# Decoder layer on eight cores: banded self attention with one set of scores, exponentiated with queries on partitions and then turned

**Profiler page.** One profiled execution on the slowest core, in us unless ns is written; L12 is line 12 of the kernel. 1 busy time (PEld: TensorE's weight loads), 2 busy tenths in 40 slices (PEclk: granted clock), 3 DMA queues, 4 the chain that ended last, 5 costly groups with the idle time before them and its releaser, 6 DMA issues.

```text
span 67.0 us, 2581 instructions; the slowest of 8 cores (65.5 to 67.0 us)
## 1 busy us (share of the span) xinstructions
PE 59.6 (89%) x1020; PEld 37.7 (56%) x1020; DVE 47.6 (71%) x149; ACT 44.8 (67%) x94; POOL 36.8 (55%) x83
## 2 busy tenths in 40 slices
PE   1999959999999999999999999989999846999930
PEld 0344527775665656886887877765745311447510
DVE  2231599938730958559859979989999999949540
ACT  5705720885357474889999699789797377898420
POOL 4078389949999953636632602873881737800000
PEclk9999999999999999999999999999999999559999
DMA  0938981255101454000000000000000000000121
GB/s 0 151 82 245 315 270 42 79 72 69 14 10 33 94 68 54 10 5 0 0 15 0 0 10 0 0 10 0 0 0 10 0 0 0 0 0 0 39 78 39
DMA packets 2955, 3.04 MB, mean 45 GB/s; under 512 B 256, under 2 KB 2688, under 8 KB 2944
## 3 DMA queue, kind: packets, MB, share of 16 engines
q1 hardware_dynamic: 2944, 2.89, 19.5%
HBM read 1.84 MB, written 0.26 MB: 31 GB/s over the span
## 4 chain that ended last, share of the span: by engine, by line
PE 55%; DVE 24%; DMA 9%; issue 3%; POOL 3%; SPq 1%; ACT 1%; DVEq 0%
DMA x_in<-in_x 9%; DVE c_neg L1003 7%; PE bank_pv L790 7%; PE bank_p L758 6%; PE bank_pv L813 4%; PE bank_p L713 4%; PE bank_p L679 3%; PE bank_a L868 2%; PE bank_a L901 2%; PE bank_p L728 2%; PE bank_c L758 2%; PE bank_p L699 2%; POOL f_rstd L477 2%; PE bank_b L858 2%; PE bank_b L802 2%
## 5 line engine op out<-in xcount | busy, mean ns | idle before, releaser
L813 PE MATMUL bank_pv<-zeros 128*128 128x512 bf16 x30 | 11.4, 484 | 1.4 <-DVE zeros L926 1.4
L1003 DVE TENSOR_REDUCE c_neg<-bank_p 128x4 bf16<-128x512 f32 x16 | 10.5, 685 | 0.1
L576 ACT ACTIVATE c_exp<-bank_p 128x512 f32<-128x512 f32 x16 | 8.9, 596 | 0.1
L576 ACT ACTIVATE s_exp<-bank_p 128x512 f32<-128x512 f32 x11 | 6.4, 599 | 3.1 <-PE bank_p L758 3.1
L996 DVE TENSOR_REDUCE s_neg<-bank_p 128x8 bf16<-128x512 f32 x8 | 5.2, 686 | 2.1 <-PE bank_p L679 2.0
L813 PEld LDWEIGHTS bank_pv<-zeros 128*128 128x128 bf16 x30 | 3.5, 121 | 4.8 <-issue 2.7
L758 PE MATMUL bank_p<-ident_b,c_neg 128*128 128x128 bf16 x64 | 6.1, 220 | 0.0
L679 PE MATMUL bank_p<-s_km,s_q 32*32 32x256 f32 x96 | 5.4, 383 | 0.0
L713 PE MATMUL bank_p<-s_qm,s_k 32*32 32x256 f32 (+1 forms) x88 | 5.1, 354 | 0.0
L790 PE MATMUL bank_pv<-c_exp,c_v 128*18 128x128 f32 x128 | 5.1, 276 | 0.1
L448 POOL TENSOR_TENSOR c_rstd<-c_var,minus_half 128x1 f32<-128x1 f32 x4 | 2.2, 560 | 5.1 <-DVE c_var L957 5.1
(11 more groups left out here) (158 smaller groups left out, 164.1 us busy)
## 6 DMA issues: line engine op xcount, KB each, us to landing
w<-in_w_second SPq DMA_DIRECT2D x1, 832.0 KB, 7.8
c_k<-c_kparts SPq DMA_DIRECT2D x12, 64.0 KB
c_kT<-in_ctx_t SPq DMA_DIRECT2D x1, 256.0 KB, 6.1
c_kn<-in_ctx_k SPq DMA_DIRECT2D x1, 256.0 KB, 8.1
out<-y_out SPq DMA_DIRECT2D x4, 64.0 KB, 1.6
w<-in_w_first SPq DMA_DIRECT2D x1, 193.0 KB, 4.5
x_in<-in_x SPq DMA_DIRECT2D x1, 192.0 KB, 5.7
x_in<-in_x SPq DMA_DIRECT2D x1, 64.0 KB, 2.0
```

Source lines behind the costliest of these rows:

```text
L576: nc.scalar.activation(exp[:, g % 2, i, :], bank[name][:], ACT.Exp, scale=SCALE)\
L813: mm(bank["pv"][:], zeros[:, 0:128], zeros[:], start=True, stop=True, skip_group_check=True)
L1003: V.tensor_reduce(c_neg[:, g, i * HPC:(i + 1) * HPC], bank[name][:].rearrange("p (j k) -> p j k", j=HPC), AX.X, ALU.max, negate=True).then ...
```

**Old kernel.**

| | before |
|---|---|
| measured, 2 executions | 68.55 and 72.88 us (median 70.72) |
| profiled execution | 68.76 us, its span 67.0 us |
| spans of the 8 cores | 65.5 to 67.0 us |
| TensorE matmul (PE) busy | 59.6 us, 89%, 1020 instructions |
| TensorE weight load (PEld) busy | 37.7 us, 56% |
| VectorE (DVE) busy | 47.6 us, 71%, 149 instructions |
| ScalarE (ACT) busy | 44.8 us, 67%, 94 instructions |
| GpSimd (POOL) busy | 36.8 us, 55%, 83 instructions |
| zero matmuls (`warm`) within PE | 11.4 us, 30 instructions |

**Reference program.**

```python
def _L0_attn_ref(x, gamma, beta, W_qkv, W_out):       # WINDOW = 32, H = 16, hd = 8
    residual = x
    mu = jnp.mean(x, axis=-1, keepdims=True)
    var = jnp.var(x, axis=-1, keepdims=True)
    xn = (x - mu) * jax.lax.rsqrt(var + EPS) * gamma + beta
    qkv = jnp.einsum('bsd,ed->bse', xn, W_qkv)
    qkv = qkv.reshape(B, S, 3, H, hd)
    q, k, v = (qkv[:, :, 0], qkv[:, :, 1], qkv[:, :, 2])
    scores = jnp.einsum('bqhd,bkhd->bhqk', q, k) * scale
    row = jnp.arange(S)[:, None]
    col = jnp.arange(S)[None, :]
    mask = (col <= row) & (col >= row - WINDOW)
    scores = jnp.where(mask[None, None], scores, -jnp.inf)
    attn = jax.nn.softmax(scores, axis=-1)
    out = jnp.einsum('bhqk,bkhd->bqhd', attn, v).reshape(B, S, D)
    out = jnp.einsum('bsd,ed->bse', out, W_out)
    return out + residual
...
x = x + _L0_attn_ref(_layernorm(x, axis=-1), L0_attn_gamma, L0_attn_beta, L0_attn_W_qkv, L0_attn_W_out)
x = x + _L0_xattn_ref(_layernorm(x, axis=-1), ctx_1024, ctx_1024)
x = x + _L0_ffn_ref(_layernorm(x, axis=-1), L0_ffn_w_gate, L0_ffn_w_up, L0_ffn_w_down)
```

**Change tried.** Self attention's scores are computed once, with queries on partitions and the band of 64 keys on the free axis. The maxima are subtracted in those same banks by one 512-column matmul for each bank, and the exponentials are taken there (two of 512 columns an item, not four). Eight 128x128 float32 transposes an item turn them (`sT`), ScalarE copies the turned tiles to SBUF (`stake`), and the value product runs with the turned tile as the stationary operand, 32 matmuls an item with 18 moving columns each, so that tokens come out on partitions and the turn `sOT` is gone. The values are therefore projected for three overlapping spans of 64 keys, even heads on the lower and odd heads on the upper half of the partitions, and copied for each item in two halves; VectorE clears their buffer at the start. The masked queries (`qm`) are no longer made. The first block of queries reads 64 keys, as the others do, under a mask of its own. The order list is new, with 19 and 10 `warm` steps where there were 19 and 11.

```diff
+SPANS = NB - 1
+BAND = 2 * HPC * NEAR
...
-const.0 warm.0 sstats.0 warm.0.1 warm.0.2 fill.0 spow.0 warm.0.3 warm.0.4 warm.0.5 warm.0.6 sbase.0 warm.0.7
...
+const.0 sstats.0 warm.0 warm.0.1 spow.0 fill.0.3 warm.0.2 aconst.0 warm.0.3 z.0 const.0.1 warm.0.4 warm.0.5 warm.0.6
+warm.0.7 hmask.0 zT.0 xn.0 warm.0.8 kp.0 qp.0 const.0.2 km.0 qc.0 sbase.0 sstats.1 spow.1 aconst.0.1 warm.0.9
+sbase.0.1 v.0 s1m.0 s1.0 s1.0.1 warm.0.10 z.1 warm.0.11 zT.1 vtake.0 warm.0.12 warm.0.13 warm.0.14 smax.0 xn.1
+smax.0.1 sneg.0 sneg.0.1 kp.1 wsum.0 v.1 qp.1 wcross.0 vtake.0.1 sexp.0 kc.1 sexp.0.1 qc.1 vtake.1 sT.0 km.1 s1m.1
+fill.0.2 s1.1 stake.0 s1.1.1 ctx.0 wmean.0 vtake.1.1 km.2 ctx.0.1 sT.0.1 smax.1.1 v.2 smax.1 stake.0.1 sbase.0.2
+sneg.1.1 spv.0 vtake.2 spv.0.1 snorm.0 sneg.1 ctx.0.2 sexp.1.1 sexp.1 sT.1.1 warm.0.15 sOn.0 s1m.2 sonT.0 stake.1.1
...
-    if step == "s2m":
-        return [SELF_BANKS[(CH * item + i) % len(SELF_BANKS)]]
+    if step == "sT":
+        return [f"p2{i}"]
     if step == "c2":
         return ["p20", "p21"]
-    if step in ("spv", "cpv"):
+    if step == "spv":
+        return ["b"] if i == 0 else []
+    if step == "cpv":
         return ["pv"] if i == 0 else []
     return LAST_FILLS.get((item, step), FILLS.get(step, []))
...
-        s_qm = sb("s_qm", [128, B, HPC, S])
         s_km = sb("s_km", [128, B, HPC, S])
-        s_v = sb("s_v", [128, B, H, PAIR])
+        s_v = sb("s_v", [128, B, SPANS, H // 2, PAIR])
         s_neg = sb("s_neg", [128, B, H], BF16)
-        s_exp = sb("s_exp", [128, 2, CH, HPC * S])
-        s_oT = sb("s_oT", [128, B, CH // 2 * S])
+        s_exp = sb("s_exp", [128, B, 2, BAND])
+        s_pT = sb("s_pT", [128, B, 2, BAND])
...
-            def masked_queries(g, i):
-                if g == 0:
-                    return
-                pool.wait_ge(*projected("a", "qp", GROUP_OF[g]))
-                G.tensor_tensor(s_qm[:, g], by_heads(s_q[:, g * S:(g + 1) * S]), masks, ALU.mult).then_inc(qm_next, 1)
...
-                    act.wait_ge(zeros_set, 2)
-                    nc.scalar.copy(s_v[:].rearrange("p b h c -> p (b h) c")[:, :, VALUES:PAIR],
-                                   zeros[:, 0:VALUES].unsqueeze(1).to_broadcast([128, B * H, VALUES]))\
-                        .then_inc(sv_zero, 1)
...
-            def v_take(p, i):
-                act.wait_ge(filled["c"], nth("c", "v", 0, p) + 1)
-                nc.scalar.copy(s_v[:, items_of(p), :, 0:HD].rearrange("p t h d -> p (t h) d"),
-                               bank["c"][:, 0:len(each_of(p)) * D].rearrange("p (a d) -> p a d", d=HD))\
-                    .then_inc(taken["c"], 1)
+            def v_take(g, odd):
+
+                act.wait_ge(filled["c"], nth("c", "v", 0, g) + 1)
+                if g == 0:
+                    act.wait_ge(sv_set, 3)
+                rows = slice(odd * HALF, (odd + 1) * HALF)
+                nc.scalar.copy(s_v[rows, g, :, :, odd * VALUES:odd * VALUES + HD].rearrange("p w t d -> p (w t) d"),
+                               bank["c"][rows, 0:SPANS * HALF].rearrange("p (a d) -> p a d", d=HD))\
+                    .then_inc(taken["c"] if odd else sv_even, 1)
...
-            def exps(a, exp):
-                def step(g, i):
-                    name = second_bank(a, g, i)
-                    act.wait_ge(filled[name], second_fill(a, g, i) + 1)
-                    wait(act, used[a], 2 * (g - 2) + i // 2 + 1)
-                    nc.scalar.activation(exp[:, g % 2, i, :], bank[name][:], ACT.Exp, scale=SCALE)\
-                        .then_inc(taken[name], 1)
-                return step
-
-            def take_products(a, oT):
-                def step(g, i):
-                    act.wait_ge(used[a], 2 * (g + 1))
-                    nc.scalar.copy(oT[:, g, :], bank["pv"][:, 0:CH // 2 * S]).then_inc(taken["pv"], 1)
-                return step
+            def self_exps(g, i):
+                act.wait_ge(s_lessened[i], g + 1)
+                nc.scalar.activation(s_exp[:, g, i, :], bank[f"p1{i}"][:], ACT.Exp, scale=SCALE)\
+                    .then_inc(taken[f"p1{i}"], 1)
+
+            def self_take(g, i):
+                act.wait_ge(filled[f"p2{i}"], nth(f"p2{i}", "sT", i, g) + 1)
+                nc.scalar.copy(s_pT[:, g, i, :], bank[f"p2{i}"][:]).then_inc(taken[f"p2{i}"], 1)
...
+            def first_key(b):
+                return max(b - 1, 0) * WINDOW
...
-                        queries = s_q[group(r), g * S + b * WINDOW:g * S + (b + 1) * WINDOW]
-                        if b:
-                            last = mm(columns[block_(b)], queries,
-                                      s_km[group(r), g, :, (b - 1) * WINDOW:(b + 1) * WINDOW],
-                                      start=False, stop=True, skip_group_check=True)
-                        else:
-                            last = mm(columns[block_(b), :, WINDOW:NEAR], queries, s_km[group(r), g, :, 0:WINDOW],
-                                      start=False, stop=True, skip_group_check=True)
+                        last = mm(columns[block_(b)], s_q[group(r), g * S + b * WINDOW:g * S + (b + 1) * WINDOW],
+                                  s_km[group(r), g, :, first_key(b):first_key(b) + NEAR],
+                                  start=False, stop=False, skip_group_check=True)
...
-            def unseen_queries(g, r):
-
-                name = bank_of("s2m", g, r)
-                free(name, "s2m", r, g)
-                if g == 0:
-                    pe.wait_ge(ident_b_set, 1)
-                    pe.wait_ge(strip_set, CH - 1)
-                for b in range(NB):
-                    first = STRIP_ZERO - b * WINDOW
-                    mm(bank[name][block_(b), :], ident_b[group(r), group(r)],
-                       strip[group(r), first:first + S].unsqueeze(1).to_broadcast([ROWS, HPC, S]),
-                       start=True, stop=False, skip_group_check=True)
-
-            def near_keys(g, r):
-
-                pe.wait_ge(*projected("b", "kp", GROUP_OF[g]))
-                if g == 0:
-                    pe.wait_ge(*projected("a", "qp", 0))
-                else:
-                    pe.wait_ge(qm_next, g)
-                columns = bank[bank_of("s2m", g, r)][:].rearrange("p (c q) -> p c q", c=HPC)
-                for b in range(NB):
-                    first, end = b * WINDOW, min((b + 2) * WINDOW, S)
-                    mm(columns[block_(b), :, first:end], s_k[group(r), g * S + first:g * S + first + WINDOW],
-                       s_qm[group(r), g, :, first:end], start=False, stop=False, skip_group_check=True)
+            def less_self_maxima(g, i):
+
+                pe.wait_ge(s_maxed[i], g + 1)
+                mm(bank[f"p1{i}"][:], ident_b[:],
+                   s_neg[:, g, i * 2 * HPC:(i + 1) * 2 * HPC].unsqueeze(2).to_broadcast([128, 2 * HPC, NEAR]),
+                   start=False, stop=True, skip_group_check=True).then_inc(s_lessened[i], 1)
+
+            def self_turn(g, i):
+
+                free(f"p2{i}", "sT", i, g)
+                pe.wait_ge(taken[f"p1{i}"], nth(f"p1{i}", "s1m", 0, g) + 1)
+                for t in range(HPC):
+                    at = slice(t * 2 * NEAR, (t + 1) * 2 * NEAR)
+                    last = tr(bank[f"p2{i}"][:, at], s_exp[:, g, i, at], ident[:])
+                last.then_inc(filled[f"p2{i}"], 1)
+
+            def self_products(g, i):
+
+                if i == 0:
+                    free("b", "spv", 0, g)
+
+                pe.wait_ge(taken[f"p2{i}"], nth(f"p2{i}", "sT", i, g) + 1)
+                for t in range(HPC):
+                    pair = i * HPC + t
+                    for b in range(NB):
+                        first = t * 2 * NEAR + b * WINDOW
+                        last = mm(bank["b"][block_(b), pair * VC:pair * VC + PAIR],
+                                  s_pT[:, g, i, first:first + WINDOW], s_v[:, g, first_key(b) // WINDOW, pair, :],
+                                  start=True, stop=True, skip_group_check=True)
+                if i:
+                    last.then_inc(filled["b"], 1)
...
-            def less_maxima(a, neg):
-
-                def step(g, i):
-                    name = second_bank(a, g, i)
-                    if a == "s":
-                        first = f"p1{i // 2}"
-                        pe.wait_ge(taken[first], nth(first, "s1m", 0, g) + 1)
-                        heads = range(i * HPC, (i + 1) * HPC)
-                    else:
-                        first = f"p1{i % 2}"
-                        pe.wait_ge(taken[first], nth(first, "c1", i // 2, g) + 1)
-                        heads = HEADS[i]
-                    for j, h in enumerate(heads):
-                        n = h if a == "s" else i * HPC + j
-                        last = mm(bank[name][:, j * S:(j + 1) * S], neg[:, g, n:n + 1].to_broadcast([128, S]),
-                                  ident_b[:], start=False, stop=True, skip_group_check=True)
-                    last.then_inc(filled[name], 1)
-                return step
...
```

(137 more changed lines are left out.)

121 lines of the change are left out of this document (46 added, 75 removed).

**Estimate beforehand.** The prediction took TensorE to bound self attention: 10.3 us removed, 5.1 and 0.4 added, about 4.8 us shorter, 3.7 of it at the end. From 68.76 us it forecast 65.0 us, range 62.8 to 67.6.

**Outcome.** Slower: a run takes 5.8% more time than it did.

The changed kernel takes 72.53 us (median of 11 executions, 71.77 to 76.28), the kernel before 69.55 us (10 executions, 68.1 to 72.88). The ratio is 1.058, 95% interval 1.053 to 1.064: it is slower by 5.8%, where 5.5% faster was forecast. The ratio leaves out the disturbed executions, such as those of 72.88 and 76.28 us, and is therefore not the quotient of the two medians.

A forecast was written before the change was run, and what follows sets the result against it.

The forecast's parts named there:

- VectorE's clearing of the values: Start of the kernel: clearing the values' buffer fits into the wait for the input, so it adds no time.
- The second masks and scores: TensorE, self attention, four items: removing the masks saves about 3.5 us and the scores 4.0 us.
- the 4.8 us for four: Self attention: TensorE's net shortening over the four items, about 4.8 us.
- The transposes: TensorE, self attention: 32 added float32 transposes of the exponentials, four taking 0.64 us, cost 5.1 us.
- The value product: TensorE, self attention: keeps 32 matmuls an item, its 1.00 us taken as unchanged.
- the danger named as the strongest way to a slower kernel: 128 value products at 60 ns, not 31 (3.8 us more), plus TensorE waiting on ScalarE's copy: 69.0 us; slower 0.07.
- the eight wide subtractions: TensorE, self attention: 8 wide matmuls at 0.22 us replace 16 groups of 0.22 us, saving 1.8 us.
- the value projection: TensorE: the narrower projection of the values adds about 0.4 us.
- The chain stood on TensorE from 9 to 38 us: Self attention, about 9 to 38 us: instructions taken from TensorE shorten the kernel until another engine fills up.
- this hop: Self attention: the additional ScalarE copy leaves TensorE waiting, named only within the way to 69.0 us.
- VectorE and ScalarE would give back part of TensorE's gain: Later work: VectorE has less time for its late work, so 3.7 of 4.8 us arrive at the end.

**Why the forecast of a faster kernel was wrong.**

**The main cause: TensorE's clock came up late.** The forecast held that VectorE's clearing of the values fits into the wait for the input, and it put the new order of the start, with fewer zero matmuls, at nothing. That step failed. VectorE waited for the input from 1.31 to 2.66 us; the three clearings last from 1.62 to 3.71 us. They delay the first statistics from 2.66 to 3.74 us, and with one zero matmul fewer in front TensorE stands idle for 0.70 us ahead of its first transpose; a few gaps more follow, as of the zero matmuls in the first 10 us ten are left of sixteen. On six of eight cores of the profiled execution TensorE then stays at 1.2 GHz until about 16 us: three zero matmuls at 13.79 us take 1.49 us, on the two early cores 0.81 us. The early cores end at 66.0 and 66.3 us and the late ones at 70.0 to 70.7 us, and the slowest core is what is timed. Which cores are late changes from one execution to the next, but each has at least one that ends at 70 us or later. Two opposite runs show it. With six zero matmuls put back, and nothing else, all cores ended within 66.1 to 66.8 us and the kernel took 69.05 us, ratio 1.009 (1.004 to 1.015) in place of 1.058. And the kernel before with a scratch tile of the same size cleared first and six early zero matmuls left out took 71.94 us, ratio 1.048 (1.041 to 1.055); there three cores rose late and five rose early and fell again. So about 4.8 to 4.9 of the 5.8 points are the opening's. With the clearing moved back instead and no zero matmul added, the ratio was 1.020 (1.011 to 1.029), so 3.8 points go with the delay and its gap; the added zero matmuls shortened that gap too (to 0.27 us on most cores), so the two parts can't be told apart further.

The granted clock of the late cores reads 1.00 in those stretches; the level shows only in the durations. The Trainium skill, "TensorE: Matmul & The Clock Gate", Part 1, states that a monitor sets one of two clock levels by how busy TensorE has been, and that its phase is not reset when a kernel starts. This case fits that: eight cores with identical starts up to 5.66 us split into two that are up and six that are not. The same part calls the ramp less than 1% of a typical kernel's span; here the late rise costs 4.4 of 70.7 us (6%), and the measurement decides.

**The matmuls taken out were overpriced.** The second masks and scores were put at 7.5 us, by adding pieces of 0.2 to 0.25 us over 32 groups. The kernel before without these 128 matmuls has TensorE busy for 29.57 us between 8 and 40 us in place of 31.95, 2.4 us less; over the whole execution the difference was 2.8 and 3.9 us on the two cores compared. That is a third to a half of the price. The small matmuls use 32x32 parts of the array, and those of the second scores ran beside those of the first in other row groups (on core 3 of the kernel before, pieces of both lie between 20.3 and 20.8 us), so that a piece of the chain was not time which leaves with it. The added terms, by the chain of waits of the changed kernel's core 3, one item:

```profile
15.21 0.34 PE bank_p L648 x8
15.55 0.54 PE bank_p L670 x16
...
16.13 0.66 PE bank_p L670 x16
16.80 0.59 PE bank_p L691 x4
17.39 0.50 PE bank_c L815 x12
17.89 0.32 PE bank_p L681
18.21 0.67 PE bank_b L704 x50
18.88 0.32 PE bank_p L681
...
19.96 0.34 PE bank_p L648 x8
...
24.69 0.34 PE bank_p L648 x8
```

From one item's first mask to the next it is 4.75 and 4.73 us. In the kernel before, core 3:

```profile
14.09 0.34 PE bank_p L656 x8
...
16.07 1.00 PE bank_pv L790 x32
...
19.05 0.34 PE bank_p L656 x8
...
23.56 0.34 PE bank_p L656 x8
```

That is 4.96 and 4.51 us: 9.5 us for two items in both kernels, where 2.4 us less were forecast (half of the 4.8 us for four). The transposes were priced a little high (0.59 and 0.44, so 1.03 us an item, for a forecast 1.3). The value product even fell from 1.00 to 0.67 us, so the danger named as the strongest way to a slower kernel, small products at 60 ns, didn't come. But the eight wide subtractions are 0.22 to 0.32 us each on this chain, 2.05 us together and not 1.76, the scores with queries on partitions, now with 64 keys for every block, take 1.02 to 1.21 us an item, where their pieces add up to 0.98 for one item before and the forecast had no term, and the value projection is 0.50 us an item (2.0 us in all, against some 0.9 in the kernel before: 1.1 more, not 0.4).

**Less work on TensorE didn't bring the end forward by as much.** The chain stood on TensorE from 9 to 38 us, and the forecast took this for a bound that moves with TensorE's work. The kernel before without the second masks and scores took 68.53 us, ratio 1.004 (0.999 to 1.009), although TensorE had 2.4 us or more less to do. Its chain went over to GpSimd's maskings. The cores with a mean clock of 0.99 or more did end 0.9 us earlier (median 64.75 us in place of 65.65), but in each execution one or two others, whose clocks averaged 0.966 to 0.974, ended at 66.6 to 66.9 us. Three of the maskings on that chain, of 1.0 us each, prepared queries only for the matmuls that were left out, so this run doesn't show what a kernel without them could reach.

In the changed kernel with the six zero matmuls put back, the transposes were cut down to one matmul for each bank. It took 71.31 us, and with the keys' transfers started earlier as well 69.53 us. A part of both times belongs to the test: it puts a memset of 0.52 us on GpSimd ahead of TensorE's first transpose, and two of the eight cores then rose late. But the cores with an early clock show no gain either. With the earlier transfers, six cores ended at 66.5 to 67.0 us without the transposes, with a first transpose 0.4 us later, and all eight at 65.9 to 66.5 us with them.

The first cross maxima on VectorE start between 29.3 and 31.3 us in the kernel before and in the changed one with the zero matmuls put back, on all eight cores of each, and the cores end 35 to 37 us later. In order: before (core 3, ends at 65.5 us), after (core 3, 66.0 us), and after with the zero matmuls, earlier keys and no transposes (core 4, 66.5 us), from the timelines of VectorE:

```profile
29.26 1.28 DVE L1003 TENSOR_REDUCE c_neg<-bank_p 128x4 bf16<-128x512 f32 x2
```

```profile
30.49 1.29 DVE L978 TENSOR_REDUCE c_neg<-bank_p 128x4 bf16<-128x512 f32 x2 [0.48 <-PE bank_p L723]
```

```profile
30.45 1.28 DVE L979 TENSOR_REDUCE c_neg<-bank_p 128x4 bf16<-128x512 f32 x2
```

From the end of the first item's value product to these maxima it is 12.2 us before (17.07 to 29.26) and 11.6 us after (18.88 to 30.49). Without the transposes, hand-offs between VectorE, ScalarE, GpSimd and TensorE lead there. The path ahead of it became longer. The first value product starts at 16.07 us before and at 18.21 us after, both on core 3. Half of that is there at the first exponential already, which starts at 11.55 and 12.62 us; the other 1.07 us lie between the exponential and the product, where the transposes and the additional ScalarE copy now stand. TensorE hardly waits there, it works on the next item; what grew is the way of the first item. The forecast looked at this hop only as possible idle time of TensorE and put it at nothing in its sum.

The forecast also held that VectorE and ScalarE would give back part of TensorE's gain. On the way to the measured time there was nothing to give back, as TensorE's pace for an item didn't change. The last 0.9% by which the repaired kernel is slower than the one before isn't split up: the longer way of the first item is a candidate, but no run takes it out alone. Starting the keys' transfers earlier left 1.007 (1.001 to 1.012), which is the same within the intervals.

**What to carry to other kernels.**

Before moving anything ahead of a kernel's first input, even onto an idle engine, look at what TensorE does in its first 10 us: here a delay of 1 us and six zero matmuls fewer cost 4.8%, because on some cores the clock level came up late or fell again. Compare the durations of one repeated matmul between cores, not the clock column alone, and don't trust one fast core, as the slowest is timed. Price concurrent small matmuls by what the engine's busy time loses without them, not by pieces of the chain, and run the kernel once with the work left out before building its replacement. Leave out with it what only serves it, as the masked queries here, see that the edit doesn't touch the first 10 us, as one memset did, and compare the cores that kept their clock as well as the time.

**What the runs showed of the hardware.**

- TensorE's level can differ between cores that have executed the same instructions at the same times: up at 5.7 us on two cores, at about 16 us on six, and it isn't always the same cores.
- The granted clock read 1.00 while 512-column bf16 matmuls took 0.43 us each (2.4 GHz: 0.22 us). The column showed the falls that came after a rise, such as 0.61 and 0.54 between 8 and 16 us in the kernel before with only the opening changed.
- One instruction on another engine can move the rise: in the changed kernel with the six zero matmuls put back, a memset of 0.52 us on GpSimd moved the first transpose from 5.66 to 6.03 us, and two of eight cores still took 1.47 and 1.49 us for three zero matmuls at 8.4 us, where all eight took 0.81 us at 7.1 to 7.2 us without it.
- Leaving out matmuls can cost time: with the transposes replaced, TensorE was busy 1.83 us of 4 between 28 and 32 us on one core, the clock then read 0.61, and that core ended at 69.3 us in place of 66.2, of which the later start explains 0.4.
- 32 products of a 128x32 stationary tile with 18 moving float32 columns took 0.74 us by the timeline and 0.67 us on the chain, so 21 to 23 ns each; 32 products of a 128x18 stationary tile with 128 moving columns took 1.00 us on the chain, 31 ns each.
